# Softplus by Exp and Ln of a limited input, its bias inside the projection, and no barrier between softplus and the scan

**Profiler page.** How to read it: one execution, slowest core, us unless ns; L and a number is a source line. 1 busy time by engine, 2 the same in 40 slices (tenths; PEclk the granted TensorE clock), 3 DMA queues, 4 the chain that set the end, 5 groups by cost and what they waited for, 6 DMA issues and landing times.

```text
span 1232.4 us, 15898 instructions
## 1 busy us (share of the span) xinstructions
PE 912.0 (74%) x4746; PEld 693.4 (56%) x4746; DVE 849.3 (69%) x1499; ACT 779.7 (63%) x1562; POOL 715.5 (58%) x536
## 2 busy tenths in 40 slices
PE   1995877877778788777279999734767649888882
PEld 1642665665656666666257777523545437666661
DVE  6755999999999998454356777443555457656646
ACT  1567888888788887332158888633555336666756
POOL 1221798999989997155573442664343560756660
PEclk9985899999999998776579999957777658988986
DMA  3002857667677673011135774211010124544306
GB/s 97 7 11 78 214 185 234 172 191 230 172 207 213 173 223 61 18 35 35 39 90 139 200 204 131 68 45 37 18 36 21 37 61 117 144 120 131 96 16 204
DMA packets 128023, 138.94 MB, mean 113 GB/s; under 512 B 16198, under 2 KB 86325, under 8 KB 127940
## 3 DMA queue, kind: packets, MB, share of 16 engines
q1 hardware_dynamic: 117820, 120.86, 35.4%
q0 software_dynamic: 9088, 16.94, 4.4%
q10 hardware_dynamic: 1032, 0.14, 0.1%
HBM read 76.60 MB, written 63.11 MB: 113 GB/s over the span
## 4 chain that ended last, share of the span: by engine, by line
PE 45%; DVE 15%; ACT 14%; issue 10%; another core or an unknown queue 7%; POOL 6%; DMA 2%; DVEq 0%; SPq 0%; ACTq 0%; POOLq 0%; PEldq 0%
PE ps L1661 8%; PE ps L1663 7%; PE ps L1662 7%; DVE arena L1285 7%; POOL arena L610 4%; PE ps L1755 3%; PE ps L1941 2%; ACT arena L831 2%; PE ps L1725 2%; PE ps L1900 2%; ACT arena L821 2%; PE ps L1763 2%; PE ps L2014 2%; PE ps L1822 1%
## 5 line engine op out<-in xcount | busy, mean ns | idle before, releaser
L610 POOL TENSOR_TENSOR arena<-arena 128x1024 f32<-128x1024 f32 x128 | 299.2, 2368 | 33.1 <-DVE arena L1285 31.8
L1285 DVE TENSOR_TENSOR_SCAN arena<-arena,ps 128x1024 f32<-128x1024 f32 x128 | 284.8, 2270 | 20.7 <-PE ps L1755 11.2
L635 POOL DMA_INDIRECT xs<-hx,slot x128 | 127.2, 994 | 138.0 <-DVE slot L1359 100.0
L1725 PE MATMUL ps<-ident,arena 128*128 128x128 f32 x1088 | 147.3, 285 | 17.7 <-POOL arena L610 14.9
L658 POOL DMA_INDIRECT yd<-yb,dest x92 | 99.5, 1081 | 84.7 <-ACT yb L938 55.6
L831 ACT ACTIVATE arena<-arena,bT 128x256 f32<-128x256 f32 x344 | 145.5, 494 | 0.0
L1725 PEld LDWEIGHTS ps<-ident,arena 128*128 128x128 f32 x1088 | 129.7, 148 | 25.6 <-POOL arena L610 20.9
L1755 PE MATMUL ps<-ident,arena 128*128 128x128 f32 x688 | 101.6, 295 | 52.6 <-DVE arena L1285 38.3
L1755 PEld LDWEIGHTS ps<-ident,arena 128*128 128x128 f32 x688 | 80.6, 150 | 95.2 <-ACT arena L831 78.1
L820 ACT ACTIVATE arena<-softplus_dt,Aneg 128x512 f32<-128x512 f32 x128 | 91.8, 717 | 39.0 <-DVE arena L1285 39.0
L1501 DVE TENSOR_TENSOR h_lo<-hs,h_hi 128x512 fp32r<-128x512 f32 x90 | 70.7, 800 | 49.8 <-ACT h_hi L917 47.2
(11 more groups left out here) (288 smaller groups left out, 2176.8 us busy)
## 6 DMA issues: line engine op xcount, KB each, us to landing
xs<-zero SPq DMA_DIRECT2D x16, 2340.0 KB, 11.1
arena<-bc_rows SPq DMA_DIRECT2D x64, 512.0 KB, 5.3
x_blk<-xs SPq DMA_DIRECT2D x52, 260.0 KB
w_raw<-in_L_ffn_w SPq DMA_DIRECT2D x58, 128.0 KB
ys<-yb SPq DMA_DIRECT2D x29, 256.0 KB, 2.5
big<-yd SPq DMA_DIRECT2D x8, 512.0 KB, 4.7
w_raw<-in_L_ffn_Wg SPq DMA_DIRECT2D x23, 128.0 KB
w_raw<-in_L_ffn_Wu SPq DMA_DIRECT2D x23, 128.0 KB
```

What stands on the lines that cost most here:

```text
L610: nc.gpsimd.tensor_tensor(hc[M % 3], h[N % 3], row.unsqueeze(1).to_broadcast([P, NG, L]), ALU.mult)\
L635: pool.indirect_dma_start(out=xs, out_offset=bass.IndirectOffsetOnAxis(ap=slot[:, q, t:t + 1], axis=0), in_=hx[:, t, :], in_offset=None).t ...
L1285: nc.vector.tensor_tensor_scan(h[N % 3].rearrange("p g t -> p (g t)"), dA[N % 2].rearrange("p g t -> p (g t)"), ps[N % 2][:, :, :].rearran ...
L1725: return nc.tensor.matmul(out_, in_, ident[:, :], is_transpose=True, start=first_, stop=False, skip_group_check=True)
```

**Timings so far.**

- median of 3 runs: 1133.61 us (1131.62 to 1135.22)
- span of the profiled execution: 1232.4 us, the only time of its own that its page gives
- mean granted TensorE clock: 0.851 of full speed
- PE, PE weight load, DVE, ACT, POOL busy: 74%, 56%, 69%, 63%, 58% of the span
- the stages of the first block in the span: start 0 to 24 us, convolution 24 to 82, softplus 82 to 114, to the first scan 124, scan to 487

**Computes.**

```python
x_main = silu(causal_conv(x_main))                      # 256 channels
dt, B_ssm, C_ssm = split(x_main @ x_proj_w, [8, 8 + 16])
dt = softplus(dt @ dt_proj_w + dt_proj_b)               # (8, 512, 256)
dA  = exp(A * dt[..., None])                            # 16 states a channel
dBx = dt[..., None] * B_ssm[:, :, None, :] * x_main[..., None]
h   = dA_t * h + dBx_t                                  # scan over 512 tokens
y_t = einsum('bdn,bn->bd', h, C_t)
```

**Change tried.** The bias becomes a ninth row of `dtw`, loaded by one more small DMA, and `dtr` gets a ninth row of ones: GpSimd sets all nine rows to 1 at the start, and ScalarE's copy fills eight. The projection then contains the bias. Softplus is now the maximum of v and Ln(1 + Exp(min(v, 20))): VectorE takes the minimum with 20 from PSUM (`cut`), ScalarE takes Exp and Ln in place, VectorE takes the maximum with PSUM (`soft_dt`). One PSUM buffer of three (`soft_bank`) goes to a batch, since the fourth, ps3, is used for the transposes of the scan. `dtr` lies in the rows of dA, the input terms and h, the other scratch in rows of hc and h.

Barrier 3 is gone. Every engine waits for what it needs: GpSimd begins u of batch 0 behind the first maximum, SyncE loads B behind its own stores and the rows of C behind the first Ln, and the transposes of B and u for the first batch stand between the projections. Batch 7 of softplus is finished inside the scan, at step 2 on ScalarE and VectorE. In the DMA queues of the start the small loads behind the new one change places between ScalarE's queue and SyncE's.

```diff
@@ -73,7 +73,7 @@
         xpw = sb("xpw", [P, NG, BC + RANK])
-        dtw = sb("dtw", [RANK, DI])
+        dtw = sb("dtw", [RANK + 1, DI])
         opw = sb("opw", [P, NG, D])
@@ -166,7 +166,8 @@
         R0, R1 = BC, BC + RANK
-        av, lt, dtr, bc_out = ring[:, 0:4, :], ring[:, 4:8, :], ring[:, 8:8 + NB, :], ring[:, 16:18, :]
+        dtr, bc_out = arena[:, 3:3 + NB, :], ring[:, 16:18, :]
+        soft_in = [arena[:, r:r + 2, :] for r in (18, 20, 12, 14)]
         dA = [arena[:, 2 * i:2 * i + 2, :] for i in range(2)]
@@ -273,7 +274,8 @@
                    (opw[:, :, :], A["L0_attn_out_proj_w"].rearrange("(g p) n -> p g n", p=P)),
-                   (dtw[:, :], A["L0_attn_dt_proj_w"]),
+                   (dtw[0:RANK, :], A["L0_attn_dt_proj_w"]),
+                   (dtw[RANK:RANK + 1, :], A["L0_attn_dt_proj_b"].rearrange("(a c) -> a c", a=1)),
                    (tap_w[:, :], A["L0_attn_conv_w"][P:2 * P, :]),
@@ -295,9 +297,10 @@
-        def fours(one):
-            for b in range(NB):
-                one(b, b % 4)
+        def soft_bank(b):
+            return ps[(b + 1) % 3]
+
+        SOFT_MAX = 20.0
@@ -430,9 +433,9 @@
                 sp.wait_ge(bc_sent[k], 16 * NB // 2)
+            bc_rows(0)
             sp.wait_ge(consts, ZERO)
-            sp.wait_ge(phase_done, ended(3))
-            bc_rows(0)
+            sp.wait_ge(pre["soft"], 1)
             for G in range(NM // 2):
@@ -558,6 +561,7 @@
             pool.sem_inc(consts, 1)
+            link(nc.gpsimd.memset(dtr[0:RANK + 1, :, :], 1.0))
@@ -610,7 +614,7 @@
-            pool.wait_ge(phase_done, ended(3))
+            pool.wait_ge(pre["dt"], 1)
             link(nc.gpsimd.memset(dA[0][:, 1, 0:1], 0.0))
@@ -789,29 +793,26 @@
-            def softplus(b, j):
-                act.wait_ge(pre["dtp"], b + 1)
-                act.wait_ge(pre["dt"], b + 1 + 2)
-                a, own = (t[:, 2 * (j % 2):2 * (j % 2) + 2, :] for t in (av, lt))
-                for g in range(NG):
-                    last = nc.scalar.activation(a[:, g, :], ps[j][:, g, :], ACT.Abs, bias=dtb[:, g:g + 1])
-                link(last)
-                link(nc.scalar.activation(a, a, ACT.Exp, scale=-1.0))
-                nc.scalar.activation(own, a, ACT.Ln, bias=1.0)\
-                    .then_inc(pre["soft"], 1)
-
-            fours(softplus)
-            barrier(act, 3)
-
-
-            def token_major_u(b):
+            def softplus(b):
+                act.wait_ge(pre["cut"], b + 1)
+                a = soft_in[b % 4]
+                link(nc.scalar.activation(a, a, ACT.Exp))
+                nc.scalar.activation(a, a, ACT.Ln, bias=1.0).then_inc(pre["soft"], 1)
+
+            def token_major_b(b):
                 act.wait_ge(sc["bt"], b + 1)
...
                     .then_inc(sc["btc"], 1)
+
+            def token_major_half(b, r):
+                act.wait_ge(sc["ut"], 2 * b + r + 1)
+                nc.scalar.activation(uT[b % 2][:, 2 * r:2 * r + 2, :].rearrange("p q c -> p (q c)"), ps[3][:, 1, :],
+                                     ACT.Copy).then_inc(sc["utc"], 1)
+
+            def token_major_u(b):
+                token_major_b(b)
                 for r in range(2):
-                    act.wait_ge(sc["ut"], 2 * b + r + 1)
-                    nc.scalar.activation(uT[b % 2][:, 2 * r:2 * r + 2, :].rearrange("p q c -> p (q c)"), ps[3][:, 1, :],
-                                         ACT.Copy).then_inc(sc["utc"], 1)
+                    token_major_half(b, r)
@@ -832,8 +833,20 @@
-            token_major_u(0)
+            softplus(0)
+            softplus(1)
+            token_major_b(0)
+            softplus(2)
+            softplus(3)
+            token_major_half(0, 0)
+            softplus(4)
+            token_major_half(0, 1)
+            softplus(5)
+            softplus(6)
+            act.wait_ge(pre["dt"], 1)
             for N in range(NM):
+                if N == 2:
+                    softplus(7)
                 if not on_dve(N):
@@ -1249,23 +1262,21 @@
-            dve.sem_inc(pre["dt"], 4)
-
-            def soft_dt(b, j):
-                w = bass.ds(b * L, L)
+            def cut(b):
+
+                dve.wait_ge(pre["dtp"], b + 1)
+                nc.vector.tensor_scalar(soft_in[b % 4], soft_bank(b)[:, :, :], SOFT_MAX, None, ALU.min)\
+                    .then_inc(pre["cut"], 1)
+
+            def soft_dt(b):
                 dve.wait_ge(pre["soft"], b + 1)
-                own = lt[:, 2 * (j % 2):2 * (j % 2) + 2, :]
-                for g in range(NG):
-                    last = nc.vector.scalar_tensor_tensor(out=dt[:, g, w], in0=ps[j][:, g, :],
-                                                          scalar=dtb[:, g:g + 1], in1=own[:, g, :],
-                                                          op0=ALU.add, op1=ALU.add)
-                link(last)
-                nc.vector.tensor_tensor(dt[:, :, w], dt[:, :, w], own, ALU.max)\
+                nc.vector.tensor_tensor(dt[:, :, bass.ds(b * L, L)], soft_bank(b)[:, :, :], soft_in[b % 4], ALU.max)\
                     .then_inc(pre["dt"], 1)
-            fours(soft_dt)
-            barrier(dve, 3)
-
+            for b in range(NB):
+                cut(b)
+                if b:
+                    soft_dt(b - 1)
@@ -1292,6 +1303,9 @@
             for N in range(NM):
+                if N == 2:
+                    soft_dt(NB - 1)
+                    dve.wait_ge(pre["dt"], NB)
                 if N % NS == 2 and N >= NS:
@@ -1706,26 +1720,21 @@
             pe.wait_ge(pre["dtr"], NB + 2)
-            def project_dt(b, j):
-                pe.wait_ge(pre["dt"], b + 1)
-                if j == 3:
-                    pe.wait_ge(pre["split"], NB)
+            pe.wait_ge(pre["split"], NB)
+            pe.wait_ge(consts, MASKED)
+
+            def project_dt(b):
+                at_least(pe, pre["dt"], b - 2)
                 for g in range(NG):
-                    last = nc.tensor.matmul(ps[j][:, g, :], dtw[:, g * P:(g + 1) * P],
-                                            dtr[0:RANK, bass.ds(b, 1), :].rearrange("p o t -> p (o t)"),
+                    last = nc.tensor.matmul(soft_bank(b)[:, g, :], dtw[:, g * P:(g + 1) * P], dtr[0:RANK + 1, b, :],
                                             start=True, stop=True)
                 last.then_inc(pre["dtp"], 1)
-
-            fours(project_dt)
-            pe.wait_ge(consts, MASKED)
-            barrier(pe, 3)
-
...
-            def token_major_u(b):
+            def token_major_b(b):
                 bank = ps[3][:, 1, :]
@@ -1765,6 +1783,8 @@
                 b, r = M // ITEMS, M % ITEMS
+                if M == 0:
+                    pe.wait_ge(pre["dt"], NB)
                 if r == 0:
@@ -1782,7 +1802,16 @@
-            token_major_u(0)
+            for b in range(3):
+                project_dt(b)
+            token_major_b(0)
+            project_dt(3)
+            project_dt(4)
+            token_major_half(0, 0)
+            project_dt(5)
+            token_major_half(0, 1)
+            project_dt(6)
+            project_dt(7)
             input_term(0)
```

More of the change, by code:

```diff
@@ L213, in mamba_moe_attention_moe_kernel @@
         ln = [sems(f"ln{k}", "mom root " * (k > 1) + "num " * (k > 0) + "norm tr xT") for k in range(4)]
-        pre = sems("pre", "wk wk_hi wk_lo x_lo conv xm xp dtr split dtp soft dt tap taps")
+        pre = sems("pre", "wk wk_hi wk_lo x_lo conv xm xp dtr split dtp cut soft dt tap taps")
         bc_sent = [sem(f"bc_sent{k}") for k in range(2)]
@@ L284, in mamba_moe_attention_moe_kernel @@
         smalls += [(xpw[:, :, 0:BC], xpw_d[:, :, RANK:RANK + BC]), (xpw[:, :, BC:], xpw_d[:, :, 0:RANK])]
-        BARRIERS = (1, 3, 4, 7, 8, 11)
+        BARRIERS = (1, 4, 7, 8, 11)
         def ended(n):
@@ L1735, in token_major_u, with token_major_half @@
                 last.then_inc(sc["bt"], 1)
+            def token_major_half(b, r):
+                bank = ps[3][:, 1, :]
                 pe.wait_ge(sc["u"], b + 1)
-                for r in range(2):
-                    if r == 0:
-                        pe.wait_ge(sc["btc"], b + 1)
-                    else:
-                        pe.wait_ge(sc["utc"], 2 * b + 1)
-                    for q in range(2):
-                        for g in range(NG):
-                            at_ = 2 * r + q
-                            last = nc.tensor.transpose(bank[:, q * DI + g * P:q * DI + (g + 1) * P],
-                                                       u[b % 2][:, g, at_ * P:(at_ + 1) * P], ident[:, :])
-                    last.then_inc(sc["ut"], 1)
+                if r == 0:
+                    pe.wait_ge(sc["btc"], b + 1)
+                else:
+                    pe.wait_ge(sc["utc"], 2 * b + 1)
+                for q in range(2):
+                    for g in range(NG):
+                        at_ = 2 * r + q
+                        last = nc.tensor.transpose(bank[:, q * DI + g * P:q * DI + (g + 1) * P],
```

(8 more changed lines are left out.)

**Outcome.** The edit saved 1.0% of the run time.

The changed kernel takes 1120.79 us in the median of 5 runs (1115.32 to 1125.67), the kernel before 1133.61 in 5 runs on the same chip (1130.37 to 1135.22): a ratio of 0.9896, with a 95% interval of 0.9877 to 0.9916, or 12.8 us less. The forecast was 1123.8, in a range of 1115 to 1130. The first scan, forecast for 113.2 us, starts at 112.81.

What follows compares the result with a forecast made beforehand. ScalarE was taken to set the pace of softplus before the scan, with TensorE next at half clock. 11.1 us gained less 1.3 lost is 9.8, so 1133.6 − 9.8 = 1123.8 us, range 1115 to 1130.

Steps and rivals of the forecast that it cites:

- TensorE becomes the pace: Projections ahead of the scan: at half clock TensorE needs 3.43 us a batch; first scan at 113.2, 11.1 us earlier.
- Covers: Projections on three buffers: batch 0's buffer is free 0.8 us before TensorE needs it, later ones 1 to 2 us.
- The scan loses 1.3: Batch 7's softplus inside the scan: its maximum and hand-over on VectorE cost 1.3 us, bounds 0 and 3.4.
- Nothing there depends on the clock time at which it began: Scan and later stages: an earlier first scan makes the scan and all later stages end earlier by as much.
- the rival of the half clock: In the scan: another 48 us at half clock, 0.36 us lost for each, 17.3 in all; 1141.1 us, chance 0.04.
- the forecast of 9.8: Whole kernel: 11.1 us gained ahead of the scan less 1.3 lost in it, 9.8 us off the time.
- The scale of the first trace: Profiled span 1232.4 us against median 1133.61: gain taken one for one, 1123.8 and span 1222.6; scaled by 0.92, 1124.6.
- The whole clock over the projections: Projections: TensorE at 1.71 us a batch, VectorE sets the pace, first scan at 105.5; 1116.2 us, chance 0.20.
- VectorE as the pace: Softplus ahead of the scan: minimum and maximum cost 2.28 us each, first scan at 119.9; 1131.5 us, chance 0.09.

Runs made afterwards that it cites:

- again: The changed kernel run and profiled a second time, with no edit: 1121.39 us against 1130.79 for the kernel before, ratio 0.9924.
- the further load: The kernel before with only the bias row loaded by one more small DMA and not used: 1129.48 us in one run.
- the copies behind the scan: The kernel before with 3 or 6 extra VectorE copies ahead of the barrier behind the scan: 1132.68 and 1138.84 us.
- the second trace of before: The kernel before profiled once more, unchanged: 1132.14 us in one run.
- the 128-row kernel: The changed kernel with the projection to dt over 128 rows in place of 9, the further moving rows zero: 1114.67 us, in a second trial 1112.98.

**Why the prediction was right, and where it was not.**

**TensorE becomes the pace: right.** TensorE is busy 20.00 of 20 us, its records are 0.86 apart (0.857 forecast), and VectorE and ScalarE wait behind it. The first scan at 112.81 and, again, 112.9, for 113.2; against 124.26 and 124.4 that is 11.5 earlier for 11.1. The steps add up as written: minimum and maximum 1.22 and 1.21 (1.23 taken), the last Ln's end at 109.2 (109.4), copies 1.69, transposes 1.97. The start was 0.8 earlier than assumed, and each return from transposes to projections cost some 0.25 that the sum left out (89.04 to 96.14 are 7.10, for 6.86).

**Covers: right.** The first maximum ends at 88.29 and the projection that needs its buffer starts at 89.04, straight behind the transposes of B: a cover of 0.7 us (0.8 forecast). GpSimd's memset took 3.50 us at the start, for 3.6, beside other work.

**The scan loses 1.3: right in size.** The maximum of batch 7 stands at 118.92 and the third scan at 120.15, 7.3 us behind the first, against 6.0 before:

```profile
128.10 6.70 DVE L1285 TENSOR_TENSOR_SCAN arena<-arena,ps 128x1024 f32<-128x1024 f32 x3 [0.29 <-PE ps L1755]
```

That is the 1.3. In this pair of traces it seems to be given back: two steps later the lag is 0.4 (13.4 us behind the first scan against 13.0), and over the whole phase 0.3 (360.1 against 359.8). But the scan of the changed kernel ran 37 us at half clock there and that of before 40, and at 0.3 us for each this hides 1.0. A straight line through the phases of nine traces (five of the kernel before, one of them with the further load and two with the copies behind the scan, and four of the changed one) gives 0.29 us for each us at half clock and 1.4 us for the change, an estimate.

**"Nothing there depends on the clock time at which it began": failed for single executions.** The stages behind the first scan do not have one length. The scan phase took 360.1 or 364.2 us from the same start, with 37 or 51 us at half clock. The price in the rival of the half clock (0.36 a microsecond, measured 0.3) was near, though the rival itself, 48 more such us, did not come. The prediction had read the clock as whole from 134 us on; over its whole scan phase the trace of before has 40 us at half, 30 of them behind 134. And the stage behind the scan took 120.8 and 120.9 for 128.8. From the second trace of before to the changed kernel's first: 11.5 from the first scan, −0.8 in the scan, 8.0 behind it, −1.9 in the rest, 16.8 in all, and the spans are 16.8 apart (1130.4 − 1113.6). To its second trace: 11.5 − 4.9 + 7.9 − 1.6 = 12.9 (1130.4 − 1117.5).

On the median the forecast of 9.8 held: 9.4 with 10 runs against 21, near 11.5 less 1.3. That terms like the 8 and the −5 average out over the runs was assumed without a row for it, and there the prediction had luck. The 12.8 of the first comparison owe some 3 us to the kernel before, which took 1133.61 in 5 runs there and 1130.23, 1130.79 and 1130.93 in 19 to 21 later ones; the time of 1123.8, counted from that 1133.61, was 3.0 above the measured 1120.79.

**The scale of the first trace: taken right.** One for one was the better choice; the extra 100 us were that execution's, as its repetition shows, and a span of 1222.6 could not be seen again.

**Rivals.** The whole clock over the projections did not come by itself: 0.52 from 84 to 104 us. With 128 rows it came, and its forecast of the scan, 105.5, was 103.8 and 104.4 (by its own terms the copies ended at 104.3, not 104.4), its time, 1116.2, was 1114.67 and 1112.98. The Trainium skill, "TensorE: Matmul & The Clock Gate", section "What's actually happening", makes the clock a matter of how busy the engine has been. The 20.00 of 20 us at half with 9 rows disagree with the plain reading of that, and so does the 128-row kernel, whole at 17.23 of 22 us. VectorE as the pace fell with the 1.22 us of the minimum and the maximum. The half clock in the scan fell with the 37 and 51 us at half, for 40 before.

**What to carry to other kernels.**

When work is taken off the pacing engine, work out at once which engine is next and at which clock it will run: here ScalarE's Abs, on its own, was worth 2.6 us, because TensorE stood right behind it at half speed. Overlapping the preparation of the next phase brought most of the gain. Before a difference of 1% is put down to an edit, look at the granted clock of the stages that the edit does not touch, and go by the medians of many runs: one trace of this kernel can lie 8 us from another in a stage that nobody changed.

**What the runs showed of the hardware that was not expected.**

- In the projections the number of rows decided TensorE's clock, and not its busy time. With 9 rows the clock was at half from 85.0 to 122.4 us, 37.4 us of which the engine was busy 32.7; with 128 rows, 119 of them zeros, it was whole until 104.8, at a smaller busy share (17.23 of 22 us), and then at half for 10.2 us. In the kernel before, 128 rows kept it whole as well, at 14.68 of 22 us. Why the rows count is not shown.
- The same stage, with the same instructions, took 121 to 132 us in seven executions, at a granted clock of 0.84 to 0.73 over its first 90 us, and the scan phase 359 to 365 us. The Trainium skill, in the section named above, says that the window in which the gate looks at the activity runs on freely and does not start anew with a kernel, and puts the penalty of the ramp, the matmuls at half clock until the clock is released, at under 1% of a typical span. No run here measures the ramp by itself; the 10.9 us (131.7 − 120.8) between the longest and the shortest of these stages are 1.0% of 1113.6, and about as much as the whole change.
